# Gates carried in the gathered token rows, and expert rows added to the residual by the gathering transfer

## What was changed

The gates are made right after the second choice and written as two extra columns of the normalized rows, which are kept in one buffer XM of 136 columns and stored in two halves after the gates. The gathered row thus brings both gates; the id product on TensorE also yields which of the two a sorted row uses. VectorE multiplies by the chosen gate while it moves the rows out of PSUM. In the last stage the gathers add into X in the transfer, the second of a tile after the first has landed; ScalarE's scaling and GpSimd's adds are gone. GpSimd's and VectorE's steps are listed in another order and cut finer.

```diff
+    RW = D + 8
-    xn_dram = nc.dram_tensor("xn_dram", (P * NT, D), F32).ap()
+    xn_dram = nc.dram_tensor("xn_dram", (P * NT, RW), F32).ap()
...
-            run_steps(B, [(load_x, 0), (store_xn, 8)])
+            run_steps(B, [(load_x, 0)])
...
+            def store_xn(half):
+                tiles = slice(half * NT // 2, (half + 1) * NT // 2)
+                sp.wait_ge(S["xm"], B)
+                sp.wait_ge(gates_made, 3)
+                sp.dma_start(xn_rows[:, tiles, :], XM[:, tiles, :]).then_inc(xn_stored[half], 16)
...
-            run_steps(NG, [(load_weights, 0), (store_experts, 4)])
+            run_steps(4, [(load_weights, 0)])
+            run_steps(2, [(store_xn, 0)])
...
             def gather_rows(t):
                 i = t % 2
                 if t >= 2:
                     pool.wait_ge(F["xgT_ps"], t - 1)
+                    pool.wait_ge(F["gates"], t - 1)
...
-            def gather_experts(t, n):
+            def add_experts(t, n, c, landed):
+                j = (t * TPB + n) * K + c
+                pool.indirect_dma_start(
+                    X[:, t * TPB + n, :], None, eo_dram,
+                    bass.IndirectOffsetOnAxis(ap=EIDX[:, j:j + 1], axis=0), compute_op=ALU.add)\
+                    .then_inc(landed, 16)
+
+            def add_first(t):
+                for n in range(TPB):
+                    add_experts(t, n, 0, first_in[t % 4 * TPB + n])
+
+            def add_second(t):
                 if t >= 4:
-                    pool.wait_ge(C["x2"], t - 3)
...
+                    pool.wait_ge(C["x2T_ps"], t - 3)
+                for n in range(TPB):
+                    k = t % 4 * TPB + n
+                    pool.wait_ge(first_in[k], xg_total + 16 * (t // 4 + 1))
+                    add_experts(t, n, 1, second_in[k])
...
             run_steps(B, [
-                (rsqrt4, 5), (finish, 9), (gather_experts1, 1), (gather_experts0, 0), (rsqrt3, 2), (add_experts, 1)])
+                (finish, 9), (add_first, 0), (rsqrt4, 5), (add_second, 1), (rsqrt3, 2)])
...
-            def weigh_experts(t, n):
-                act.wait_ge(e_in[t % 4 * TPB + n], 32 * (t // 4 + 1))
-                for c in range(K):
-                    rows, tile = e[t % 4][:, n, c, :], t * TPB + n
-                    act.activation(rows, rows, ACT.Copy, scale=GW[:, c, tile:tile + 1])\
-                        .then_inc(C["weighed"], 1)
...
+            dve.wait_ge(gates_exp, 2)
+            dve.reciprocal(XM[:, :, D], GS[:]).then_inc(gates_made, 1)
+            dve.wait_ge(gates_made, 2)
+            dve.tensor_tensor(XM[:, :, D + 1], GE[:], XM[:, :, D], ALU.mult).then_inc(gates_made, 1)
             dve.wait_ge(counts_ps, 1)
...
-                dve.tensor_copy(eo[i][:], bank[6 + i].rearrange("p (n d) -> p n d", n=G)).then_inc(F["eo"], 1)
+                dve.wait_ge(F["gate"], t + 1)
+                dve.tensor_tensor(eo[i][:], bank[6 + i].rearrange("p (n d) -> p n d", n=G),
+                                  gate[i][:].unsqueeze(2).to_broadcast([P, G, D]), ALU.mult).then_inc(F["eo"], 1)
+
+            def choose_gates(t):
+                i = t % 2
+                dve.wait_ge(F["xgT_ps"], t + 1)
+                dve.tensor_tensor(gates[i][:], xg[i][:, :, D:D + K], choice[:, bass.ts(t, G), :], ALU.mult)\
+                    .then_inc(F["gates"], 1)
+                dve.wait_ge(F["gates"], t + 1)
+                dve.tensor_reduce(gate[i][:], gates[i][:], AX.X, ALU.add).then_inc(F["gate"], 1)
...
             run_steps(NG, [
-                (rest_weights, 0), (rest_x, 0), (keep_rows, 2)])
+                (rest_weights, 0), (rest_x, 0), (keep_rows, 2), (choose_gates, 0)])
...
             run_steps(B, [
-                (products_q0, 2), (products_q1, 2), (products_kv, 1), (sums, 1), (maxima, 0), (gate_values, 5)])
+                (products_q0, 2), (products_q1, 2), (products_kv0, 1), (products_kv1, 1), (sums, 1), (norm_q0, 1),
+                (norm_k, 1), (norm_q, 1), (maxima, 0), (gate_values, 5)])
```

More of the change, by code:

```diff
@@ L113, in build @@
         SIDX = sb("SIDX", [P, NS], U32)
-        GW = sb("GW", [P, K, NT])
+        choice = sb("choice", [P, NS, K])
         centering = sb("centering", [P, P])
@@ L117, in build @@
         WC = sb("WC", [P, 3 * D + 1])
-        xm = two("xm", [P, TPB, D])
         def norm_buffers(i):
@@ L134, in build @@
         h = two("h", [P, FB, G * P])
-        xg = two("xg", [P, G, D])
+        xg = two("xg", [P, G, RW])
+        gates = two("gates", [P, G, K])
+        gate = two("gate", [P, G])
         eo = two("eo", [P, G, D])
-        outer, ctx_a = ctx, ExitStack()
+        outer, ctx_ar, ctx_a = ctx, ExitStack(), ExitStack()
+        ctx = ctx_ar
+        XM = sb("XM", [P, NT, RW])
         ctx = ctx_a
@@ L169, in build @@
         OHLO = sb("OHLO", [P, CH, P, CW], F16)
-        OHHI = sb("OHHI", [P, CH, NS, CW], F16)
-        OHID = sb("OHID", [P, CH, NS, CW], F16)
+        OHROW = sb("OHROW", [P, CH, 2 * NS, CW], F16)
         spare = sb("spare", [P, 1])
         ctx_r.close()
+        ctx_ar.close()
         ctx = ctx_c = ExitStack()
-        e = [sb(f"e{i}", [P, TPB, K, D]) for i in range(4)]
         x2T = two("x2T", [P, T])
@@ L224, in build @@
         gates_exp = sem("gates_exp")
+        gates_made = sem("gates_made")
+        choice_made = sem("choice_made")
         hi_made = sem("hi_made")
@@ L236, in build @@
         w_in = [sem(f"w_in{i}") for i in range(2)]
-        F = {n: sem("f_" + n) for n in """xgT_ps xhi xlo whi wlo h_ps h out_ps eo""".split()}
+        F = {n: sem("f_" + n) for n in """xgT_ps xhi xlo whi wlo h_ps h out_ps gates gate eo""".split()}
         xg_in = [sem(f"xg_in{i}") for i in range(2 * G)]
         eo_stored = [sem(f"eo_stored{i}") for i in range(2)]
-        e_in = [sem(f"e_in{i}") for i in range(4 * TPB)]
-        C = {n: sem("c_" + n) for n in """heads weighed x2_0 x2 x2T_ps x2T proj proj_v qmax kmax qk0 qk qke0 qke p1_0 p1 pT_ps pT
+        first_in = xg_in
+        second_in = [sem(f"second_in{i}") for i in range(4 * TPB)]
+        xg_total = 16 * NG // 2
+        C = {n: sem("c_" + n) for n in """heads x2T_ps x2T proj proj_v qmax kmax qk0 qk qke0 qke p1_0 p1 pT_ps pT
             ksum qsum rks rqs rks_std qn0 qn tv_ps p2_0 p2 x3T0_ps x3T_ps x3T x3_ps x3 y40 y4 y4T_ps y4T rk_ps relu th ka v_ps
@@ L246, in build @@
         consts = 17
+        q_order = [q % CH for q in range(CH // K, CH // K + CH)]
         def outer_kv(i, n):
@@ L293, in store_experts, with load_next_weights @@
                     .then_inc(eo_stored[t % 2], 16)
-            run_steps(NG, [(load_weights, 0), (store_experts, 4)])
+            run_steps(4, [(load_weights, 0)])
+            run_steps(2, [(store_xn, 0)])
+            def load_next_weights(t):
+                if t >= 4:
+                    load_weights(t)
+            run_steps(NG, [(load_next_weights, 0), (store_experts, 4)])
             def store_out(t):
@@ L358, in rsqrt @@
                     .then_inc(norm["nmr"], 1)
+            pool.memset(XM[:, :, D + K:], 0.0).then_inc(gates_made, 1)
             def rsqrt1(t):
@@ L382, in _ @@
             for s in xn_stored:
-                pool.wait_ge(s, 16 * B // 2)
+                pool.wait_ge(s, 16)
             def gather_rows(t):
@@ L398, in _ @@
                 pool.wait_ge(s, 16 * NG // 2)
-            def gather_experts(t, n):
-                if t >= 4:
-                    pool.wait_ge(C["x2"], t - 3)
-                for c in range(K):
[L404 to L421, removed]
+            def add_experts(t, n, c, landed):
[8 more added lines that the diff above has]
+            def add_second(t):
+                if t >= 4:
+                    pool.wait_ge(C["x2T_ps"], t - 3)
[3 more added lines that the diff above has]
+                    add_experts(t, n, 1, second_in[k])
             def rsqrt3(t):
@@ L501, in apply2 @@
                 act.wait_ge(N2["nmr"], t + 1)
[L502 to L505, removed]
+                i = t % 2
+                for n in range(TPB):
+                    act.activation(XM[:, t * TPB + n, 0:D], X[:, t * TPB + n, :], ACT.Identity,
+                                   scale=norm2["rstd"][i][:, n:n + 1], bias=norm2["nmr"][i][:, n:n + 1])\
+                        .then_inc(S["xm0" if n == 0 else "xm"], 1)
             def keep_logits(t):
@@ L532, in _ @@
             act.wait_ge(gates_exp, 1)
+            act.activation(GS[:], GE[:], ACT.Copy, bias=1.0).then_inc(gates_exp, 1)
             act.activation(spare[:], GE[:, 0:1], ACT.Gelu).then_inc(tables_made, 1)
@@ L563, in _ @@
             act.wait_ge(F["h"], FB * NG)
-            act.activation(spare_c[:], GW[:, 0, 0:1], ACT.Exp)
+            act.activation(spare_c[:], neg_half[:, 0:1], ACT.Exp)
             def squares(t, nb, norm, scratch, square_sums):
@@ L678, in _ @@
             run_steps(B, [
-                (weigh_experts0, 0), (evac_y4, 4), (center3, 1), (squares3, 1), (variance3, 1), (evac_p, 2),
```

(66 more changed lines are left out.)

## What the kernel has to compute

```python
x = x + _L0_attn_ref(_layernorm(x), ...)
x = x + _L0_ffn_ref(_layernorm(x), Wr, W1, W2)      # B, T, D, FF, E, TOP_K = (8, 256, 128, 512, 8, 2)
x = x + _L1_attn_ref(_layernorm(x), ...)
x = x + _L1_ffn_ref(_layernorm(x), ...)

def _L0_ffn_ref(x, Wr, W1, W2):
    logits = xf @ Wr.T
    topk_vals, topk_idx = jax.lax.top_k(logits, TOP_K)
    w = jax.nn.softmax(topk_vals)
    sort_idx = jnp.argsort(topk_idx.reshape(-1))
    rev = sort_idx // TOP_K
    sw = w.reshape(-1)[sort_idx]
    chunks = xf[rev].reshape(Ne, S // Ne, Ds)        # S = 8192 sorted rows
    h = jax.nn.gelu(jnp.einsum('ecd,edf->ecf', chunks, W1), approximate=False)
    eo = jnp.einsum('ecf,efd->ecd', h, W2).reshape(S, Ds)
    return jnp.zeros((N, Ds)).at[rev].add(eo * sw[:, None])
```

## The kernel as it stood

| | us |
|---|---|
| median of 3 runs | 408.1 (406.65 to 409.48) |
| the profiled execution: time | 407.34 |
| its span in the trace | 405.6 |
| busy in the span: PE / PEld / DVE / ACT / POOL | 343.5 / 311.6 / 246.0 / 232.7 / 232.9 |
| L405 POOL gathers of expert rows, x64 | 62.6 |
| L391 POOL gathers of token rows, x64 | 61.7 |
| L586 ACT scaling by the gates, x64 | 22.1 |

### One profiled run, no edit

The page is one execution under the profiler, slowest core; times in us unless marked ns, Lnnn a source line. Parts: engine busy times, 40 slices in busy tenths (PEclk is TensorE's granted clock), DMA queues, the critical chain, the costliest instruction groups (busy, mean ns, idle before and its releaser), DMA issues.

```text
span 405.6 us, 7622 instructions
## 1 busy us (share of the span) xinstructions
PE 343.5 (85%) x2436; PEld 311.6 (77%) x2436; DVE 246.0 (61%) x618; ACT 232.7 (57%) x725; POOL 232.9 (57%) x379
## 2 busy tenths in 40 slices
PE   3799999736479999999999236899999999999972
PEld 2689999515259999999999225799999998999961
DVE  2499998789212313231322017999999989999900
ACT  3479998550024425342535044688888888887750
POOL 6256763530576656565600287788888888874231
PEclk9999999955569999999999758999999999999988
DMA  4112111130011441443240111011111111110011
GB/s 146 35 29 76 57 53 40 40 116 2 26 53 52 144 126 56 142 145 117 68 144 26 65 45 34 27 35 34 33 48 40 40 40 44 53 44 21 15 40 39
DMA packets 15943, 24.23 MB, mean 60 GB/s; under 512 B 3488, under 2 KB 9632, under 8 KB 15904
## 3 DMA queue, kind: packets, MB, share of 16 engines
q1 hardware_dynamic: 11808, 15.35, 11.2%
q0 software_dynamic: 4096, 8.40, 8.0%
HBM read 15.34 MB, written 8.39 MB: 59 GB/s over the span
## 4 chain that ended last, share of the span: by engine, by line
PE 71%; POOL 9%; DVE 7%; issue 7%; ACT 2%; DMA 1%; POOLq 0%; DVEq 0%; ACTq 0%; SPq 0%
PE psum L1130 15%; PE psum L1087 14%; PE psum L1076 4%; PE psum L1078 4%; PE psum L1077 4%; PE psum L1112 3%; PE psum L966 3%; PE psum L999 2%; POOL e L405 2%; PE psum L1123 2%; PE psum L1189 2%; POOL rstd L353 2%; PE psum L1064 2%; PE psum L1149 2%; PE psum L1204 2%
## 5 line engine op out<-in xcount | busy, mean ns | idle before, releaser
L391 POOL DMA_INDIRECT xg<-xn_dram,SIDX x64 | 61.7, 964 | 56.8 <-PE psum L1064 21.4
L405 POOL DMA_INDIRECT e<-eo_dram,EIDX x64 | 62.6, 978 | 42.6 <-DMA eo_dram<-eo 25.6
L1130 PE MATMUL psum<-ident,p 128*128 128x128 f32 x512 | 64.9, 275 | 0.0
L1130 PEld LDWEIGHTS psum<-ident,p 128*128 128x128 f32 x512 | 58.5, 142 | 1.9 <-DVE p L900 0.2
L1087 PE MATMUL psum<-W2s,h 128*128 128x128 f32 x512 | 59.6, 275 | 0.0
L1087 PEld LDWEIGHTS psum<-W2s,h 128*128 128x128 f32 x512 | 58.4, 192 | 0.1
L934 DVE TENSOR_TENSOR p<-qn,psum 128x1024 f32<-128x1024 f32 x32 | 37.6, 1217 | 4.9 <-PE psum L1149 4.8
L551 ACT ACTIVATE xhi<-psum 128x512 fp32r<-128x512 f32 x16 | 9.4, 590 | 53.2 <-PE psum L1064 53.2
L900 DVE TENSOR_TENSOR p<-qke,psum 128x1024 f32<-128x1024 f32 x32 | 38.1, 1215 | 2.6 <-ACT qke L620 2.6
L558 ACT ACTIVATE h<-psum 128x512 f32<-128x512 f32 x64 | 33.3, 608 | 2.0 <-PE psum L1078 1.7
L860 DVE TENSOR_TENSOR xlo<-psum,xhi 128x512 fp32r<-128x512 f32 x16 | 11.0, 688 | 36.6 <-ACT xhi L551 36.6
(11 more groups left out here) (172 smaller groups left out, 887.9 us busy)
## 6 DMA issues: line engine op xcount, KB each, us to landing
eo_dram<-eo SPq DMA_DIRECT2D x16, 256.0 KB, 3.6
X<-x SPq DMA_DIRECT2D x16, 128.0 KB, 2.4
xn_dram<-xm SPq DMA_DIRECT2D x16, 128.0 KB, 1.7
W1s<-w SPq DMA_DIRECT2D x8, 256.0 KB, 2.9
W2s<-w SPq DMA_DIRECT2D x8, 256.0 KB, 3.3
out<-fin SPq DMA_DIRECT2D x16, 128.0 KB, 1.8
xg<-xn_dram,SIDX POOLq DMA_INDIRECT x64, 2.6
e<-eo_dram,EIDX POOLq DMA_INDIRECT x64, 2.6
```

What stands on the lines that cost most here:

```text
L391: pool.indirect_dma_start(xg[i][:, j, :], None, xn_dram, bass.IndirectOffsetOnAxis(ap=SIDX[:, t * G + j:t * G + j + 1], axis=0))\
L405: pool.indirect_dma_start(e[t % 4][:, n, c, :], None, eo_dram, bass.IndirectOffsetOnAxis(ap=EIDX[:, j:j + 1], axis=0))\
L1130: ins = pe.matmul(dst, part, ident[:], start=(j == 0), stop=(j == len(parts) - 1), is_transpose=True)
```

## Measured

The edit cost 3.6% of the run time.

The changed kernel takes 422.62 us (median of 6 runs, 421.96 to 422.85) against 407.8 us (406.65 to 409.48), a ratio of 1.0362 with a 95% interval of 1.0338 to 1.0386. It is slower. The profiled execution has a span of 420.9 us against 405.6 us.

What follows compares the result with a forecast made beforehand. TensorE was taken to bound the last stage. Steady state 0 to -1.5 us, its start 0 to +1, routing 0 to +1.5, experts 0: sum -1.5 to +2.5, likeliest -0.6, or 407.5 us, range 402.5 to 413.0.

Steps and rivals of the forecast that it cites:

- in steady state I count only what TensorE idles: Last stage, steps: beside a full TensorE only its idle time, about 0.1 us a step, can be gained.
- six issues again: Start of last stage: six gather issues to 236.7 us, then a 2.5 us landing, make the first tile ready at 239.2.
- 0 to +1 was forecast: Start of last stage: first tile 1.2 us later, second tile's last gather one microsecond earlier, net 0 to +1 us.
- 0 to -1.5 was forecast: Last stage in steady state: the removed scalings and adds save 0 to 1.5 us in all.
- The strongest way to slower: Last stage: accumulating doubles the 0.94 us issue, GpSimd needs about 9.7 us in a step of 9, end near 419 us.
- Routing: Before the first gather: the normalized rows, stored in one piece after the gates, cost 0 to +1.5 us.
- the late store of 2.2 MB: Routing: store after the gates takes at most 17 us, ending by 106 us against the first gather at 104.7.
- The expert stage: Expert stage: gains only small VectorE work beside a full TensorE, so 0 us.

## Looking back

### Why the prediction was wrong

**The main cause.** A gather that accumulates occupies GpSimd 1.57 us instead of 0.98, 64 times, and GpSimd, which works off its operations one behind the other, had no room for it. Its step in the last stage became 10.0 us, where the step with plain gathers into the same rows is 8.75, and it set the pace. With the adding in the transfer dropped and all else kept, the kernel took 404.49 us instead of 422.62 (0.1 to 0.7% under the kernel before, which took 406.18 beside it); with 0.64 us of dummy GpSimd work behind each such plain gather it took 423.05 us; with the accumulating gathers kept and one 0.73 us add per step moved from GpSimd to VectorE it took 417.96 us. All three follow GpSimd's time.

**The step that failed: TensorE taken as the limit ("in steady state I count only what TensorE idles"), and "six issues again" of 1.2 us at the start of the last stage.** Both rest on an accumulating gather costing GpSimd what a plain one does, and on GpSimd having room. The gather cost 1.85 us from start to start where 1.25 was assumed. At the start of the last stage ten gathers come before the first variance operation: 17.6 us instead of 13.6, +4.0 us where 0 to +1 was forecast. In the steps, four gathers cost about 2.4 us more and the dropped adds gave back 1.5, so most steps with the last add in them went from 9.14 us in the trace of before to 10.0: over the 15 steps +12.0 us where 0 to -1.5 was forecast. Had the gather cost what a plain one does, the forecast of about no change would have held: that is the kernel of 404.49 us, in which a routing 2.7 us longer is made up elsewhere.

**How the slack was misread.** Between 300 and 390 us of the trace of before, GpSimd was busy 61.90 of 90 us, which looked like a third free. That sum leaves out up to 0.3 us ahead of each gather, and it averages over the last 25 us, which hold no gathers; between 300 and 360 us it is 50.56 of 60. One step of GpSimd in that trace, with the wait in brackets:

```profile
302.90 0.73 POOL L429 TENSOR_TENSOR rstd<-veps,neg_half 128x2 f32<-128x2 f32 x1
...
305.34 0.70 POOL L437 TENSOR_TENSOR rstd<-veps,neg_half 128x2 f32<-128x2 f32 x1 [0.20 <-ACT veps L579]
...
312.18 0.74 POOL L429 TENSOR_TENSOR rstd<-veps,neg_half 128x2 f32<-128x2 f32 x1
```

In these 9.28 us GpSimd waits for another engine for 0.20. TensorE, busy 59.48 of 60 us between 300 and 360 us, was not the limit in such steps either: with plain gathers and GpSimd's adds left out the same matmuls took 8.75 us a step, and TensorE was shown just as busy, 59.92 of 60, with 493 matmuls in place of 477. With only ScalarE's scaling taken away the steps stayed at 9.24 us. So GpSimd, by its work or its order, had the pace there before the change already. An engine that runs in order beside a full one can itself be nearly full; start-to-start times of one repeated operation show it.

**A landing counted from the wrong end.** The forecast put the first tile 1.2 us later, with a landing of 2.5 us behind the end of the sixth issue. The trace of before counts a landing from the start of its issue (the fourth token-row gather is issued at 108.73 us, and there its 2.49 us begin). With the gathers plain, TensorE took up the last half of the first tile 8.8 us after the first gather, against about 9 before, and that of the second tile 13.8 after it, against about 16. In the change it was 12.6 and 20.0.

**The strongest way to slower named the right mechanism, and came near by luck.** It named the longer issue of the accumulating gather and put the end near 419 us; the kernel took 422.62. It supposed twice the issue time and got 1.6 times. Its GpSimd step of 9.7 us is worked back to a load of 7.4 before the change, where the trace shows about 8.9; the two errors offset each other. It also left out the 4 us at the start of the stage and the routing.

**Routing: right in sign, wrong in cause.** 0 to +1.5 us was forecast for the late store of 2.2 MB; the stretch grew by 2.8 us. The store was no part of it: its halves were issued at 88.1 and 88.6 us and landed 5.1 us after issue, some 12 us before the first gather. The cost was the id product on TensorE, which makes the row ids of the gathers and was not in the sum at all: half of its 64 matmuls became 128 columns wide instead of 64. At the lower clock that is granted there (0.50 of full speed, the 1.2 GHz level) a narrow quarter takes 2.18 us, and the 11.83 us of the whole leave 3.7 us for a wide one (an estimate from these two), where VectorE delivers the tiles of a quarter every 2.34 us. With the product narrow in all quarters and the rest of the change kept, the stretch was 25.2 us again and the kernel took 419.7 us.

**What held.** The expert stage was forecast unchanged and is (124.0 us against 124.55), with the gate multiplied in on the way out of PSUM at 692 ns, as the copy took 691. Taking ScalarE's scalings away brought nothing on the path: with the gate half alone, and plain gathers and adds as before, the kernel took 410.33 us, slower than before by 0.7 to 1.5%, its last stage kept its pace, and its routing took the same 27.8 us as in the change.

The Trainium skill says on the page "DMA: Bandwidth & Descriptors", section "SWDGE vs HWDGE vs iDMA", that adding during a DMA is to be had only from GpSimd, where software computes the descriptors. The trace agrees as far as it goes: the cost appears as GpSimd's own time, 1570 ns against 978. The same page of the Trainium skill, section "Anatomy of one DMA — SWDGE (gpsimd) path", calls descriptor generation small, with many descriptors emitted before its cost shows up. Here the issue took 0.6 us more from the first accumulating gather on, and the measurement decides; that descriptors fill these 0.6 us is not shown, only that 112 more packets per gather go with them.

Not settled: whether the longer landing (3.3 us against 2.6) would cost anything in a kernel in which GpSimd is not full. The dummy work reproduced the time without it, so here it is hidden. What GpSimd does in the 0.6 us more per gather is open too.

### What to carry to other kernels

Folding an add into a gather did not take work off GpSimd here, it moved it into the issue: 0.6 us more per 128 rows against half a 0.73 us add saved per gather, a net loss. Before relieving one engine in a pipeline, list one step of every in-order engine from start to start, issue gaps included, and price the new form of a transfer as work of the engine that issues it. Widening a product to carry a second result can make it slower than its producer: at the lower clock a wide quarter took an estimated 3.7 us where the producer delivered one every 2.34, and the difference lay on the path.

### What the runs showed of the hardware

- An indirect gather of 128 rows of 512 bytes held GpSimd 0.98 us on average when it copied and 1.57 us when it added, and landed after 2.6 and 3.3 us.
- The software queue (that of GpSimd's gathers) moved 4096 packets for 128 plain gathers, 32 each. With 64 of them accumulating it moved 11264; less 64 times 32 that is 144 for each accumulating gather, for the same rows.
- Behind an accumulating gather the records of GpSimd overlap: the rstd at 303.81 us begins inside the gather of 302.73 that lasts 1.55, and shows 1.22 us where it shows 0.72 behind a plain one. The sums of GpSimd's groups of instructions overstate there; starts are to be compared.
- Two stores of 1088 KB in rows of 8.7 KB landed 5.1 us after issue, where a 256 KB store took 3.3.
